# Projection matmuls taken half by half, two images stacked by engines, and a new head order in a self-attention kernel

## The edit

Four parts. (1) In `theta_phi`, the loop over halves is now outside the loop over the two channel chunks. (2) For images 0 and 15, theta and phi are put into the stack by ScalarE, VectorE and GpSimd (`plain_...`), without transfers. (3) The order of the head is new on each engine; theta and phi of image 2 are projected before the maxima of image 0 are turned, and x of image 2 is loaded earlier. (4) In each stage the first half of the next x is rounded ahead of theta, its remainder is made ahead of the third `e_lo`, and the loads of x are issued ahead of the transfers into the stack.

```diff
-                for c in range(CC):
-                    for h in range(2):
+                for h in range(2):
+                    for c in range(CC):
                         last = nc.tensor.matmul(tp_bank(i)[TP * h:TP * (h + 1), :], w_sb[:, c, 0:TP],
                                                 x_t[:, i % 3, h, c, :], start=(c == 0), stop=(c == CC - 1))
...
             theta_phi(1)
-            values(1, 0)
             scores(0, 0)
             scores(0, 1)
-            values(1, 1)
+            values(1, 0)
             scores(0, 2)
             scores(0, 3)
+            theta_phi(2)
             turn_max(0)
+            values(1, 1)
             mix(0)
-
             scores(1, 0)
-            theta_phi(2)
             shifted(0, 0)
             shifted(0, 1)
             scores(1, 1)
             mix(1)
+            values(2, 0)
             shifted(0, 2)
-            values(2, 0)
...
+            def plain_theta_high(i):
+                act.wait_ge(tp_ready, i + 1)
+                for h in range(2):
+                    nc.scalar.copy(theta[0:DK, i % 3, HALF * h:HALF * (h + 1)],
+                                   tp_bank(i)[TP * h:TP * h + DK, :]).then_inc(plain_hi_ready, 1)
+
+            def plain_copies(i):
+                act.wait_ge(phi_hi_ready, 2 * i + 2)
+                nc.scalar.copy(phi[DK:2 * DK, i % 3, :], phi[0:DK, i % 3, :].bitcast(f32)).then_inc(plain_phi_copied, 1)
+                act.wait_ge(plain_hi_ready, 2 * plain_before(i) + 2)
+                nc.scalar.copy(theta[2 * DK:THETA, i % 3, HALF:Q],
+                               theta[0:DK, i % 3, HALF:Q].bitcast(f32)).then_inc(plain_copied[1], 1)
...
+            def theta_copy(i):
+                pool.wait_ge(plain_hi_ready, 2 * plain_before(i) + 1)
+                nc.gpsimd.tensor_copy(theta[2 * DK:THETA, i % 3, 0:HALF],
+                                      theta[0:DK, i % 3, 0:HALF].bitcast(f32)).then_inc(plain_copied[0], 1)
...
+            def plain_phi_pool(i):
+                dve.wait_ge(tp_ready, i + 1)
...
+                for h in range(2):
+                    rows = slice(TP * h + DK, TP * (h + 1))
+                    last = v.tensor_reduce(phi_max[rows, :], tp_bank(i)[rows, :].rearrange("p (w n) -> p n w", w=WIN),
+                                           AX.X, ALU.max)
+                last.then_inc(phi_pooled, 1)
+
+            def plain_theta_low(i):
+                for h in range(2):
+                    pixels = slice(HALF * h, HALF * (h + 1))
+                    dve.wait_ge(plain_hi_ready, 2 * plain_before(i) + h + 1)
+                    v.tensor_tensor(theta[DK:2 * DK, i % 3, pixels], tp_bank(i)[TP * h:TP * h + DK, :],
+                                    theta[0:DK, i % 3, pixels].bitcast(f32), ALU.subtract).then_inc(plain_lo_ready, 1)
...
-            for h in range(2):
-                load_t(1, h)
-            theta_into_stack(0)
-            for h in range(2):
-                load_t(2, h)
+            for i in (1, 2):
+                for h in range(2):
+                    load_t(i, h)
...
                 a, b, d = s, s - 1, s - 2
+                for h in range(2):
+                    if a + 2 < B:
+                        load_t(a + 2, h)
                 theta_into_stack(a)
                 max_into_stack(b)
-                for h in range(2):
-                    if a + 2 < B:
-                        load_t(a + 2, h)
...
-                if s > 2:
+                if a < LAST:
+                    x_high(a + 1, 0)
+                if s > 2 and a < LAST:
                     theta_high(a)
...
+                if s > 2 and a < LAST:
+                    x_low(a + 1, 0)
...
                 e_low(d, 2)
                 e_low(d, 3)
```

More of the change, by code:

```diff
@@ L109, in nonlocal_block @@
         theta_in, phi_in = sem("theta_in"), [sem(f"phi_in{s}") for s in range(2)]
+        plain_hi_ready, plain_lo_ready = sem("plain_hi_ready"), sem("plain_lo_ready")
+        plain_copied, plain_phi_copied = [sem(f"plain_copied{h}") for h in range(2)], sem("plain_phi_copied")
         phi_pooled, phi_hi_ready, phi_lo_ready = sem("phi_pooled"), sem("phi_hi_ready"), sem("phi_lo_ready")
@@ L125, in loads_t, with phi_loads @@
             return 16 * (i // 3) if i % 3 == 0 and h == 0 else 16 * (i // 3 + 1)
+        def phi_loads(i):
+            return 16 * ((i + 1) // 2)
         def theta_loads(i):
-            return 6 * 16 * (i + 1)
+            return 6 * 16 * i
         def neg_loads(i):
@@ L134, in max_row, with plain, plain_before @@
             return theta[THETA + r:THETA + r + 1, i % 3, :].bitcast(f32).rearrange("r (t n) -> r t n", t=TILES)
+        def plain(i):
+            return i == 0 or i == LAST
+        def plain_before(i):
+            return 0 if i == 0 else 1
         def real(i):
@@ L152, in theta_into_stack @@
             def theta_into_stack(i):
-                sp.wait_ge(theta_hi_ready, i + 1)
+                sp.wait_ge(theta_hi_ready, i)
                 for h in range(2):
@@ L161, in theta_into_stack @@
                              phi[0:DK, i % 3, :].bitcast(f32)).then_inc(phi_in[i % 2], 16)
-                sp.wait_ge(theta_lo_ready, i + 1)
+                sp.wait_ge(theta_lo_ready, i)
                 for h in range(2):
@@ L187, in _ @@
             theta_into_stack(1)
+            max_into_stack(0)
             for h in range(2):
                 load_t(3, h)
-            max_into_stack(0)
             for s in range(2, LAST):
                 a, b, d = s, s - 1, s - 2
-                theta_into_stack(a)
-                max_into_stack(b)
                 for h in range(2):
@@ L197, in _ @@
                         load_t(a + 2, h)
+                theta_into_stack(a)
+                max_into_stack(b)
                 store(d, 0)
@@ L201, in _ @@
                 store(d, 1)
-            theta_into_stack(LAST)
             max_into_stack(LAST - 1)
@@ L231, in theta_phi @@
                 if i == 2:
-                    pe.wait_ge(theta_lo_ready, 1)
+                    pe.wait_ge(plain_lo_ready, 2)
                     pe.wait_ge(phi_pooled, 1)
@@ L259, in values @@
                 elif i > 1:
-                    pe.wait_ge(theta_lo_ready, i + h)
+                    if i == LAST and h == 1:
+                        pe.wait_ge(plain_lo_ready, 4)
+                    else:
+                        pe.wait_ge(theta_lo_ready, i + h - 1)
                     pe.wait_ge(phi_pooled, i + h)
@@ L276, in scores @@
             def scores(i, n):
+                if plain(i) and n in (0, 2):
+                    pe.wait_ge(plain_copied[n // 2], plain_before(i) + 1)
+                    pe.wait_ge(plain_lo_ready, 2 * plain_before(i) + n // 2 + 1)
                 if n == 0:
-                    pe.wait_ge(theta_in, theta_loads(i))
-                    pe.wait_ge(phi_in[i % 2], loads(i))
+                    if plain(i):
+                        pe.wait_ge(plain_phi_copied, plain_before(i) + 1)
+                    else:
+                        pe.wait_ge(theta_in, theta_loads(i))
+                        pe.wait_ge(phi_in[i % 2], phi_loads(i))
                     pe.wait_ge(phi_hi_ready, 2 * i + 2)
@@ L489, in theta_high @@
                 act.wait_ge(tp_ready, i + 1)
-                if i > 0:
+                if i > 1:
                     act.wait_ge(theta_in, theta_loads(i - 1))
                 nc.scalar.copy(theta_hi[:, :], tp_bank(i)[:, :]).then_inc(theta_hi_ready, 1)
+            def plain_theta_high(i):
[9 more added lines that the diff above has]
+                               theta[0:DK, i % 3, HALF:Q].bitcast(f32)).then_inc(plain_copied[1], 1)
             def phi_high(i):
@@ L530, in _ @@
             x_high(0, 1)
+            plain_theta_high(0)
             x_high(1, 0)
-            theta_high(0)
             phi_high(0)
+            plain_copies(0)
             x_high(1, 1)
@@ L539, in _ @@
             x_high(2, 0)
+            neg_high(0)
+            g_high(0)
+            theta_high(2)
             x_high(2, 1)
-            g_high(0)
-            neg_high(0)
             G_high(0)
             g_high(1)
-            theta_high(2)
             exps(0, 0)
             exps(0, 1)
+            phi_high(2)
             G_high(1)
-            phi_high(2)
             exps(0, 2)
@@ L559, in _ @@
                     exps(d, 3)
[L560 to L565, removed]
+                elif a == LAST:
+                    plain_theta_high(a)
+                    exps(d, 2)
+                    phi_high(a)
+                    plain_copies(a)
+                    exps(d, 3)
+                if a < LAST:
                     x_high(a + 1, 1)
@@ L606, in g_low @@
                                         ALU.subtract).then_inc(g_lo_ready, 1)
+            def theta_copy(i):
+                pool.wait_ge(plain_hi_ready, 2 * plain_before(i) + 1)
+                nc.gpsimd.tensor_copy(theta[2 * DK:THETA, i % 3, 0:HALF],
```

(54 more changed lines are left out.)

## The program it belongs to

```python
theta = x @ W_theta                      # (1024, 32)
phi   = maxpool2x2(x @ W_phi)            # (256, 32)
g     = maxpool2x2(x @ W_g)              # (256, 128)
beta  = softmax(theta @ phi.T, axis=-1)  # (1024, 256)
out   = gamma * ((beta @ g) @ W_o) + x   # (1024, 256)
```

## Where the time went without the edit

| what | value |
|---|---|
| time, median of 2 runs | 243.56 us |
| time of the profiled execution | 244.66 us |
| span of the profiled execution | 242.8 us |
| TensorE busy | 226.0 us (93%) |
| VectorE, GpSimd, ScalarE busy | 183.9, 166.1, 134.8 us |
| one steady stage (52 to 66 us) | 14.0 us, TensorE busy 13.90 us |
| matmuls of L238 (theta and phi) | 128 records, median 592 ns |
| first scores of image 0 start at | 17.09 us |
| first scores of image 1 start at | 28.38 us, after a transfer into the stack |

### Its profile

One profiled execution on the slowest core, in us unless ns is written; L12 is line 12 of the kernel. 1 busy time (PEld: TensorE's weight loads), 2 busy tenths in 40 slices (PEclk: granted clock), 3 DMA queues, 4 the chain that ended last, 5 costly groups with the idle time before them and its releaser, 6 DMA issues.

```text
span 242.8 us, 4344 instructions
## 1 busy us (share of the span) xinstructions
PE 226.0 (93%) x1400; PEld 182.8 (75%) x1400; DVE 183.9 (76%) x459; ACT 134.8 (56%) x258; POOL 166.1 (68%) x119
## 2 busy tenths in 40 slices
PE   7952799999999999999999999999999999989994
PEld 4431459797896969797896969798796969779894
DVE  4535548798787878798787879699787879697775
ACT  3434157574837465584837465584838465544640
POOL 1354639977777959777776959777786959742770
PEclk9998589999999999999999999999999999999999
DMA  6449711886959495886949496886959595747644
GB/s 221 179 137 311 212 32 41 277 315 189 391 124 381 157 335 206 283 306 183 387 136 375 161 311 228 283 306 165 399 153 331 172 337 223 267 153 261 227 202 179
DMA packets 20309, 57.88 MB, mean 238 GB/s; under 512 B 3648, under 2 KB 4928, under 8 KB 20288
## 3 DMA queue, kind: packets, MB, share of 16 engines
q1 hardware_dynamic: 19888, 57.42, 69.1%
q10 hardware_dynamic: 400, 0.20, 0.3%
HBM read 33.88 MB, written 16.78 MB: 209 GB/s over the span
## 4 chain that ended last, share of the span: by engine, by line
PE 80%; DMA 7%; SPq 5%; POOL 2%; ACT 2%; issue 1%; DVE 0%; ACTq 0%
PE out L390 18%; PE proj L238 11%; PE proj L265 10%; PE proj L390 8%; PE shift L350 6%; PE score L295 6%; PE shift L390 6%; PE proj L272 5%; PE score L322 5%; DMA theta<-theta_lo 4%; PE score L390 4%; SPq L157 3%; DMA x_t<-in_xt 3%; POOL e_lo L600 2%; ACT theta_hi L492 1%
## 5 line engine op out<-in xcount | busy, mean ns | idle before, releaser
L600 POOL TENSOR_TENSOR e_lo<-e_sb,e_hi 128x512 fp32r<-128x512 f32 x64 | 81.6, 1288 | 53.3 <-ACT e_sb L527 53.3
L595 POOL TENSOR_TENSOR x_lo<-x_t,x_hi 128x1024 fp32r<-128x1024 f32 x30 | 71.7, 2392 | 2.0 <-ACT x_hi L482 2.0
L524 ACT ACTIVATE e_hi<-shift 128x512 fp32r<-128x512 f32 x60 | 36.2, 603 | 21.0 <-PE shift L350 19.7
L679 DVE TENSOR_REDUCE neg_parts<-score 128x2 f32<-128x512 f32 x64 | 43.7, 686 | 3.9 <-PE score L295 2.8
L390 PE MATMUL out<-G_lo,e_hi 128*128 128x258 f32 x132 | 37.4, 283 | 0.0
L390 PE MATMUL out<-G_hi,e_hi 128*128 128x258 f32 x132 | 37.4, 283 | 0.0
L390 PE MATMUL out<-G_hi,e_lo 128*128 128x258 f32 x132 | 37.2, 282 | 0.0
L527 ACT ACTIVATE e_sb<-shift 128x512 f32<-128x512 f32 x60 | 36.1, 602 | 0.0
L705 DVE SCALAR_TENSOR_TENSOR y_sb<-out,r_sum,x_n 128x256 f32<-128x256 f32 x66 | 31.9, 484 | 4.2 <-DVE r_sum L696 0.5
L482 ACT CAST x_hi<-x_t 128x1024 fp32r<-128x1024 f32 x31 | 31.3, 1052 | 3.6 <-DMA x_t<-in_xt 3.6
L238 PE MATMUL proj<-x_t,w_sb 128*64 128x512 f32 x128 | 32.6, 632 | 0.3 <-DMA x_t<-in_xt 0.3
(11 more groups left out here) (108 smaller groups left out, 477.0 us busy)
## 6 DMA issues: line engine op xcount, KB each, us to landing
x_t<-in_xt SPq DMA_DIRECT2D x32, 512.0 KB, 5.2
x_n<-in_xn SPq DMA_DIRECT2D x32, 512.0 KB, 7.6
out<-y_sb SPq DMA_DIRECT2D x31, 512.0 KB, 6.2
theta<-theta_hi SPq DMA_DIRECT2D x64, 64.0 KB, 3.8
theta<-theta_lo SPq DMA_DIRECT2D x32, 64.0 KB, 2.5
phi<-phi SPq DMA_DIRECT2D x16, 32.0 KB, 3.1
theta<-neg_hi ACTq DMA_DIRECT2D x16, 4.0 KB
theta<-neg_lo SPq DMA_DIRECT2D x16, 4.0 KB
```

The lines of the kernel that those rows point to most:

```text
L524: nc.scalar.activation(e_hi[:, i % 2, n, :], shift_bank(i, n)[:, :], ACT.Exp)
L595: nc.gpsimd.tensor_tensor(x_lo[:, i % 2, h], x_t[:, i % 3, h], x_hi[:, i % 2, h].bitcast(f32), ALU.subtract).then_inc(x_lo_ready, 1)
L600: nc.gpsimd.tensor_tensor(e_lo[:, i % 2, n, :], e_sb[:, n, :], e_hi[:, i % 2, n, :].bitcast(f32), ALU.subtract).then_inc(e_lo_ready, 1)
L679: v.tensor_reduce(neg_parts[:, 2 * n:2 * n + 2], score[n % 2][:, :].rearrange("p (t k) -> p t k", t=2), AX.X, ALU.max, negate=True).then_i ...
```

## Measured

The kernel now needs 2.8% less time.

| | before | after |
|---|---|---|
| time, median of 2 runs | 243.56 us | 236.46 us (236.01 to 236.92) |
| time of the profiled execution | 244.66 us | 236.01 us |
| span of the profiled execution | 242.8 us | 234.1 us |
| start of L238 (after: L246) for image 3 | 45.65 us | 40.98 us |
| start of it for image 15 | 209.85 us | 201.46 us |

The ratio is 0.972, with a 95% interval of 0.964 to 0.979: faster. The last three rows of the table divide the 8.7 us by which the two spans differ. The head, up to the projection of image 3, is 4.67 us shorter. The 12 stages between images 3 and 15 take 160.48 us where they took 164.20 us, so 13.37 us each where they took 13.68 us: 3.72 us. The tail is 0.31 us shorter.

The account below looks back on a forecast made before the run. TensorE was taken to bound the steady stages but not the head, where the savings lie. The sum was 243.6 - 6.5 (head) - 1 (end) + 1 (order by halves) = 237 us, range 231 to 251 us.

Parts of the forecast that it names:

- Rounding and loading x earlier gives nothing in a stage: Steady stages: TensorE is busy 13.90 of 14.00 us, so moving work of engines with slack should give nothing.
- the scores of image 0 come 3 to 4 us earlier, those of image 1 about 6, and image 2 is projected by then: Head: scores of image 0 3 to 4 us earlier, image 1 about 6, theta and phi of image 2 already done.
- 6.5 us of the head's idle time and half clock are saved: Head: of 8.7 us idle (10 to 25 us), 1.6 more until 30 us and some 3 for half clock, 6.5 saved.
- Image 15 by engines saves at most about 1 us at the end: End: stacking image 15 by engines saves at most the third wait for transfers into the theta stack, about 1 us.
- The order by halves costs only little, 1 us in all: Theta and phi projection: record pairs are one call's, or halves still overlap; some 0.05 us per image, 1 us in all.
- The forecast's other case: Theta and phi projection: halves run one after the other, up to 1.5 us per image, 260 us; slower by over 2%: 0.3.

## Afterwards

### Why the prediction was right, and which of its steps were wrong

The prediction said 237 us and faster; 236.46 us was measured. That the number came so close is partly luck. The main causes are two. First, GpSimd makes the remainder of the next x earlier, so that `g_lo` no longer ends after TensorE has come to the product that needs it: 13.37 us per stage instead of 13.68, 3.7 us in 12 stages (2.8 us in a second execution of the changed kernel, in which two stages were longer). With only that remainder put back, the stage was 13.69 us and the span 2.8 us longer than that of the changed kernel run beside it. Second, ScalarE, VectorE and GpSimd put image 0 into the stack in place of transfers: the head is 4.7 us shorter (3.9 us in the second execution). In the kernel before, SyncE issued the seven transfers of image 0 one after the other, about 0.6 us each, from 11.24 to 15.65 us, and the last landed at 17.05 us; the engines' copies and remainders of the same rows, 0.4 to 0.7 us each, run on three engines side by side. With image 0 through transfers again, all else changed, image 3 was projected from 45.72 us on, as in the kernel before (45.65 us), instead of 41.76 us in the changed kernel run beside it.

Point by point:

- *Rounding and loading x earlier gives nothing in a stage, since TensorE is busy for 13.90 of 14.00 us.* This step failed. It took the busy share of matmuls for proof that nothing waited. Each stage held a wait of about 0.3 us for `g_lo`, most of which the recorded length of the matmul ahead covered; the weight loads before showed it as 12 waits, 3.3 us in all. With x loaded and rounded earlier and its remainder made earlier, and nothing else changed in the kernel before, a stage took 13.40 us. The Trainium skill, on its page Perfetto Trace Analysis, in the note at its opening on judging how close a kernel is to roofline, calls matmul busy time a bad measure because matmuls are pipelined, and names the busy share of the weight loads as one of two to use instead. The traces here agree: busy matmuls rose from 13.90 to only 14.00 us of 14, busy weight loads from 11.50 to 11.66, while the stage became 0.31 us shorter.
- *In the head, the scores of image 0 come 3 to 4 us earlier, those of image 1 about 6, and image 2 is projected by then.* This held: 17.09 to 13.59 us, 28.38 to 21.88 us, and image 2 is projected at 16.29 us, where it was at 29.11.
- *6.5 us of the head's idle time and half clock are saved.* The mechanism was right and the size too large: 4.7 us. The forecast counted 8.7 us of idle time between 10 and 25 us and 1.6 us more until 30 us; the stretches give 7.0 and 1.6 us, so 8.7 us is both together, and in the changed kernel 4.2 us of it are left. Image 1 came 6.5 us earlier, but then new waits took some back. TensorE waited 2.3 us for VectorE's pooling of g of image 1, which now stands behind other work of VectorE. In the stage of image 2 the new order of GpSimd has a remainder of x ahead of `g_lo`, which it had not before, and TensorE waited 1.1 us for it, 0.6 us in the second execution (in the kernel before there was no wait there).
- *Image 15 by engines saves at most about 1 us at the end.* The tail was 0.3 us shorter: the wait of 1.2 us for a transfer of theta is gone from it, but a wait of 0.7 us for VectorE's remainder of theta came, and one of 0.9 us for the negated maxima (0.3 us in the second execution). Nor is it shown that the engines saved even that: in the kernel before with only x loaded, rounded and its remainder made earlier, where image 15 still went through transfers, the tail took 32.29 us, against 32.64 and 32.33 us in two executions of the changed kernel.
- *The order by halves costs only little, 1 us in all.* It costs nothing. Both orders take 1.87 us per image, and with alternating matmuls put back into the changed kernel the time was 236.98 us against 237.43 us. The forecast's other case, that the halves run one after the other, for 1.5 us more per image and 260 us, did not come true.

So the sum was 6.5 + 1 - 1 = 6.5 us, and the spans show 4.7 + 0.3 + 3.7 = 8.7 us (7.1 us by the medians). The forecast time was close because a gain that it left out stood against a head, a tail and a cost that it made too large.

Not settled: how eight records of an f32 projection overlap so that the order does not matter. Both orders show the same pattern, four weight loads at once and then two and two, 0.43 to 0.48 us apart; a record does not tell which half it belongs to. Nor was the stacking of image 0 by engines tried with the old order of the head, so it is shown that the new order alone gives the head nothing, but not that the stacking alone would give all. Image 15 by engines was not taken back alone.

### What to carry to other kernels

A stage whose matmuls look busy nearly all the time can still hold a wait at the same place in every stage: compare the starts of neighbouring matmuls, and read the waits of the weight loads for a row that counts once per stage. Such a wait may be removed on an engine with slack by order alone, if a long instruction that nobody waits for yet is moved out from in front of a short one that TensorE needs, into time in which that engine waits anyway. In a head, count what an early idle stretch costs together with the half clock behind it, and read again what waits last once the first wait is gone.

### What the runs showed of the hardware

Two orders of f32 matmuls, half by half and alternating, into two sets of 64 output partitions of one PSUM bank took the same 1.87 us for eight records.

The granted clock has two levels in these traces, 1.00 and 0.50 (2.4 and 1.2 GHz). In the kernel before it fell while TensorE stood idle between 20.96 and 24.14 us (a mean of 0.60 between 22 and 23 us, then 0.50), and it was back by 33 us, after TensorE had been busy without a break from 28.38 us on. At half clock, matmuls of 512 columns are recorded as 0.63 us that otherwise are 0.39 us (kernel after, at 28.23 and 30.61 us), and in the kernel before the projection of an image took 3.5 us (from 29.11 to the next matmul at 32.61 us) instead of 1.87. The Trainium skill, on its page TensorE: Matmul & The Clock Gate, section "What's actually happening", calls the throttled state the default that activity releases; the traces agree, since in this head the clock fell while TensorE idled and came back while it worked. A wait early in a head thus costs more than it lasts: with image 0 put through transfers, TensorE stood idle for 3.1 us and the first scores started 1.8 us later than in the changed kernel beside it (15.77 and 13.98 us); the clock was at 0.50 from 16 to 22 us, and the projection of image 2, with the same work between, started 3.7 us later (20.34 and 16.68 us).
